# A two-layer Mamba and attention block on one core: the next sample's input moves to another buffer and is loaded later, and a store of SyncE moves two groups earlier

## The chip, the cores and the metric

The kernel runs on one core of one Trainium2 chip. The metric is the device time of one execution in microseconds (us). The core has five engines that run their own instruction lists and meet at semaphores: TensorE (PE), VectorE (DVE), ScalarE (ACT), GpSimd (POOL) and SyncE (SP), which here only issues transfers. An engine that waits at a semaphore holds back everything behind it in its own list.

## The reference

Eight samples of 384 channels by 1024 positions go through two layers. What matters here, cut down:

```python
# layer 0, per sample: u, z from one projection of the normalised x
deltaA = exp(delta[..., None] * A);  deltaBu = (delta * u)[..., None] * B     # 16 states
h = dA * h + dBu;  y = sum over states of h * C                               # forwards and backwards
y = (y + u * D) * silu(z);  x = x + res_scale * (scale_mod * (fwd + bwd) @ out_proj + local_conv_gate)
# layer 1, per sample
t = t + attention(layernorm(t))     # causal, 6 heads of 64
t = t + ffn(layernorm(t))           # 384 -> 1536 -> 384, weights from Kronecker products
```

## The kernel before

Channels lie on the partitions, in KT = 3 blocks of 128; a sample's 1024 positions lie along the free dimension. The recurrence of a sample is cut into 96 **rows**: row r is direction r // 48, state n = r % 48 // 3 and channel block k = r % 3. Three rows that share a state form a group g (32 groups). For each row ACT makes the decays (`decay`, L777), POOL the input (`input_row`, L1309: `du * b_row`), DVE scans (`scan_row`, L1140) and multiplies by the C row (`output_row`, L1148), and POOL adds the product to `y` with an accumulating transfer (`sum_row`, L1324). The B and C rows of group g are broadcast from HBM by SP in `load_rows` (L339) into one of two slots each, so b_row of group g waits until POOL has finished group g-2, and c_row until DVE has (`m1_done`, `m2_done` at 3(g-1)).

POOL holds five buffers `hb`. Its list is: input row q, then the sum of row q-2; a new input also waits for the landing of the accumulation that last used its buffer. Three extra places, q = 18 to 20, carry the skip term of the backward direction and no input row, so row 18 is place 21.

While sample b runs its recurrence (layer 0), layer 1 of sample b-1 is fitted between the rows by a plan written by hand. The plan gives each step a row, and each engine goes through its own list in that order. Layer 1's steps with rows: the first layer norm 18 to 23, projections 24 to 31, attention 32 to 61, then

```python
+ [("ctx_t", t, S1 + t // 3) for t in range(6)] + [("wo", t, S1 + 2 + t // 3) for t in range(6)]
+ [("wo_add", t, S1 + 3 + t // 2) for t in range(6)]
+ [("next_square", 0, S1 + 4), ("next_mean", 0, S1 + 4), ("next_rstd", 0, S1 + 5), ("next_norm", 0, S1 + 6)]
+ norm(1, S1 + 5, 2) + [("next_in", t, S1 + 7 + t // 2) for t in range(6)]
```

with S1 = 63, and the feed-forward part in rows 74 to 95. `next_square` to `next_in` prepare sample b+1: ACT squares its input `xnext`, PE averages the squares, ACT makes the inverse root, DVE normalises, PE projects. At a row, ACT does the row's early items (`next_square`), then the decay of row r+1, then the late ones (`next_rstd`); DVE does scan, product, then late items (`wo_add`, `next_norm`).

SP's list for a sample (L379): store the forward B and C rows to HBM, load groups 0 and 1; then for g = 2 to 33 load group g, at g = 7 store the backward B and C rows (`store_rows(b, 1)`, L334, which waits for `narrow_copies(b, 1)` of ACT, in row 18) and load the weights `k_w` and `v_w`, and then do SP's part of the plan for rows 3(g-2) to 3(g-2)+2 (`beside_rows`, L350). The load of the next sample's input (`load_next`, L311) comes at row 49, and that of the input projection `ip_w` (L367) at row 64, both as parts of this. All of SP's transfers go out on one queue (q1); POOL's accumulations have another (q0).

`xnext` is the buffer `du_f` (delta times u of the forward direction, read by POOL until row 47); the squares `xsq` are in `area2`, which also holds u of the forward direction, then the values `vtok` of attention (read by PE until its last value product), then the second layer norm's `xn2`. `du_f` holds the feed-forward's hidden values from row 77.

Seven samples (b = 1 to 7) run both layers, b = 0 layer 0 alone, and a last pass layer 1 alone. Six of them (b = 1 to 6) prepare a next sample inside the plan; b = 0 does it after its rows.

Of the kernel before, what the change touches and what calls it, by code (L numbers as in the profile page):

```python
# [24 lines left out]
NS = 16  # L25
# [9 lines left out]
ROWS = 2 * NS * KT  # L35
DROWS = NS * KT
# [21 lines left out]
NG = len(GROUPS)  # L58
# [52 lines left out]
def hybrid_block(nc, x, chan, scal, k128, k32, w_in, w_x, w_dt, w_out, wq, wk, wv, wo, fc1, fc2, pr1, pr2, kept, bc_rows, out):  # L111
    with ExitStack() as ctx:
# [30 lines left out]
        du_f = sb("du_f", [128, KT, L])  # L143
# [26 lines left out]
        def tiled(area):  # L170
            return area[:, 0:KT * L].rearrange("p (k t) -> p k t", k=KT)
# [2 lines left out]
        xnp = area0[:, :].rearrange("p (k h w) -> p k h w", k=KT, h=HH + 2)  # L174
        up = area1[:, :].rearrange("p (k t) -> p k t", k=KT)
        uc_f = tiled(area2)
        xnext, xsq, rstd = du_f[:, :, :], tiled(area2), prob
        gate = [prob[:, :], hb[4][:, :], hb[3][:, :]]
        soft = [[hb[0], hb[1], hb[2]], [prob] * KT]
        uc = [uc_f, uc_b]  # L180
# [128 lines left out]
        @block.sync  # L309
        def _(sp):  # L310
            def load_next(b):  # L311
                sp.dma_start(xnext, x[b].rearrange("(k p) t -> p k t", p=128)).then_inc(xn_in, 16)

            sp.dma_start(ip_w, w_in.rearrange("(k p) e -> p k e", p=128)).then_inc(win_in, 16)
            load_next(0)
            for dst, src in ((vec[:, :, :], chan.rearrange("(k p) v -> p k v", p=128)),
                             (consts[:, :], k128[:, 0:256]), (early[:, :], k128[:, 256:512]),
                             (small[0:1, 0:2], scal[:, :]),
                             (prob[0:KI, 0:2 * C], k32[:, :]),
                             (small[0:12, 2:3], fc2[:, :]),  # L320
                             (small[0:12, 3:4], pr2[:, :]),
                             (xp_w[:, :, :], w_x.rearrange("(k p) e -> p k e", p=128)),
                             (dt_w[0], w_dt[:, :]), (dt_w[1], w_dt[:, :]),
                             (fc_raw[0:KI, :], fc1[:, :]), (fc_raw[KI:2 * KI, :], fc1[:, :]),
                             (fc_raw[2 * KI:3 * KI, :], fc1[:, :]), (fc_raw[3 * KI:4 * KI, :], fc1[:, :]),
                             (pr_w[:, :, :], pr1.rearrange("(f p) i -> p f i", p=128))):
                sp.dma_start(dst, src).then_inc(consts_in, 16)

            def load_weight(dst, src, landed):
                sp.dma_start(dst[:, :, :], src.rearrange("(k p) e -> p k e", p=128)).then_inc(landed, 16)  # L330

            load_weight(op_w, w_out, op_in)

            def store_rows(b, d):  # L334

                sp.wait_ge(xd_evac, at(4, b, 2 * d + 2))
                sp.dma_start(bc_rows[d], bc_raw[d]).then_inc(bc_out[d], 16)

            def load_rows(b, g):  # L339

                d, n, s = g // NS, g % NS, g % 2
                sp.wait_ge(m1_done, at(ROWS, b, KT * (g - 1)))
                if g in (0, NS):
                    sp.wait_ge(bc_out[d], at(16, b, 16))
                sp.dma_start(b_row[s][:, :], bc_rows[d, n:n + 1, :].broadcast_to([128, L])).then_inc(b_in[s], 16)
                sp.wait_ge(m2_done, at(ROWS, b, KT * (g - 1)))
                sp.dma_start(c_row[s][:, :], bc_rows[d, NS + n:NS + n + 1, :].broadcast_to([128, L]))\
                  .then_inc(c_in[s], 16)

            def beside_rows(kind, n, b, more):  # L350

                a = b - 1
                if (kind, n) == ("proj", 5):
                    sp.wait_ge(pj_ready, at(NPJ, a, 6))
                    if not alone(b):
                        load_weight(op_w, w_out, op_in)
                elif (kind, n) == ("scores", LAST[NH - 2] + 2):

                    sp.wait_ge(s_ready, at(NG, a, LAST[NH - 2] + 1))
                    load_weight(o_w, wo, o_in)  # L360
                elif (kind, n) == ("ctx_t", 0) and not alone(b) and not more:
                    sp.wait_ge(s_ready, at(NG, a, NG))
                    load_weight(v_w, wv, v_in)
                elif (kind, n) == ("ctx_t", 5) and more:

                    sp.wait_ge(ct_evac, at(6, a, 6))
                    sp.dma_start(ip_w, w_in.rearrange("(k p) e -> p k e", p=128)).then_inc(win_in, 16)  # L367
                elif (kind, n) == ("wo", 5) and not alone(b) and not more:
                    sp.wait_ge(wo_ready, at(6, a, 6))
                    load_weight(k_w, wk, k_in)  # L370
                elif (kind, n) == ("scores", 16) and more:

                    sp.wait_ge(m1_done, at(ROWS, b, DROWS))
                    load_next(b + 1)
                elif (kind, n) == ("mlp_add", 1):
                    sp.wait_ge(x2_ready, at(2, a, 2))
                    sp.dma_start(out[a].rearrange("(k p) t -> p k t", p=128), xa[:, :, :]).then_inc(out_dma, 16)

            def iteration(b, layer0, layer1, more):  # L379
                if layer0:  # L380

                    sp.dma_start(kept[b], x[b]).then_inc(kept_set, 16)

                    store_rows(b, 0)
                    load_rows(b, 0)
                    load_rows(b, 1)
                    if layer1:
                        sp.wait_ge(op_ready, at(6, b, 0))
                        load_weight(q_w, wq, q_in)
                    for g in range(2, NG2 + 2):  # L390
                        if g < NG2:
                            load_rows(b, g)
                        if g == 7:
                            store_rows(b, 1)
                            if layer1:
                                load_weight(k_w, wk, k_in)
                                load_weight(v_w, wv, v_in)
                        if g == NS + 2 and more and not layer1:
                            sp.wait_ge(m1_done, at(ROWS, b, DROWS))
                            load_next(b + 1)  # L400
                        for r in range(KT * (g - 2), KT * (g - 1)):
                            for kind, n in beside(r, layer1, more):
                                beside_rows(kind, n, b, more)

                    sp.wait_ge(da_ready, at(ROWS, b, ROWS))
                    for k in range(KT):
                        sp.wait_ge(kept_add[k], at(16, b, 16))
                    sp.dma_start(xres[:, :, :], kept[b].rearrange("(k p) t -> p k t", p=128)).then_inc(kept_in, 16)
                    if not more:
                        sp.wait_ge(op_ready, at(6, b, 6))  # L410
                        load_weight(q_w, wq, q_in)
                else:
                    for kind, n in ALONE:
                        beside_rows(kind, n, b, more)

            for b in range(NB + 1):
                iteration(b, b < NB, b > 0, b < NB - 1)
            sp.wait_ge(out_dma, 16 * NB)
            sp.wait_ge(win_in, 16 * (NB - 1))
            sp.wait_ge(xn_in, 16 * NB)  # L420
            sp.wait_ge(kept_set, 16 * NB)
            sp.wait_ge(kept_in, 16 * NB)
            sp.wait_ge(q_in, 16 * NB)
            sp.wait_ge(k_in, 16 * NB)
            sp.wait_ge(v_in, 16 * NB)
            sp.wait_ge(op_in, 16 * NB)
            sp.wait_ge(o_in, 16 * NB)
# [315 lines left out]
        def _(act):  # L743
# [126 lines left out]
            def item(kind, n, b, early):  # L870
# [111 lines left out]
                        act.copy(rr[:, c * HALF:(c + 1) * HALF], pW[0:KI, 3, :]).then_inc(r_evac, 1)  # L982
                elif kind == "next_square" and early:
                    act.wait_ge(xn_in, at(16, b + 1, 16))
                    act.wait_ge(du_ready, at(6, b, 3) if not isinstance(b, int) or b >= 0 else 0)
                    act.wait_ge(pv_done, at(NG, b, 0))
                    for k in range(KT):
                        act.activation(xsq[:, k, :], xnext[:, k, :], ACT.Square).then_inc(sq_ready, 1)  # L988
                elif kind == "next_rstd" and not early:

                    act.wait_ge(ms_ready, at(2, b + 1, 2))
                    act.wait_ge(tr_ready, at(2 * NG, b, 0))
                    act.activation(rstd[:, :], pT, ACT.Ln, bias=eps6).then_inc(ms_log, 1)
                    act.wait_ge(ms_log, at(1, b + 1, 1))
                    act.activation(rstd[:, :], rstd[:, :], ACT.Exp, scale=-0.5).then_inc(rstd_ready, 1)
                elif kind == "next_in" and not early:
                    copy_u(b + 1, n)
# [420 lines left out]
```

## Time and profile before

| | us |
|---|---|
| median of 3 runs | 4634.02 |
| lowest and highest of them | 4626.85, 4640.89 |
| the profiled execution, its own time | 4626.85 |
| its span, first to last instruction | 4625.1 |
| DVE busy | 3660.9 (79%) |
| PE busy | 3441.6 (74%) |

The span lies 1.75 us inside the execution's own time. A sample takes about 540 us; the sample shown below is b = 3, and rows of the trace are given at its times from the start of the span. The times of a row of the recurrence can be counted off from DVE's scans: b = 3's row 0 starts at 1646.43, row 18 at 1720.35, row 66 at 1992.50.

### The profile page before, as it was taken

What the parts mean: (1) busy time and instruction counts of PE and PEld (TensorE: products, weight loads), DVE (VectorE), ACT (ScalarE), POOL (GpSimd) and SP (SyncE); (2) the same over time, 40 slices, a digit from 0 to 9 for tenths busy, and PEclk for the clock granted to TensorE, in tenths of its full rate; (3) what the DMA queues carried; (4) which work ended last, traced back from release to release, by engine and by line L of the source; (5) the groups of instructions that cost most, each with busy time, mean ns of one, the idle gap of its engine ahead of it and who ended that gap; (6) DMA issues with size and microseconds to landing.
All of it is one profiled execution on the core that took longest, in us unless ns stands there. A gap on an engine that the chain in (4) does not pass through costs nothing.

```text
span 4625.1 us, 40268 instructions
## 1 busy us (share of the span) xinstructions
PE 3441.6 (74%) x11610; PEld 1751.9 (38%) x11626; DVE 3660.9 (79%) x2793; ACT 2462.0 (53%) x3459; POOL 2572.7 (56%) x1628
## 2 busy tenths in 40 slices
PE   6400778878788778877788787887788787886897
PEld 2100335523365224632256233652346322562372
DVE  5999777889688987889878897889878898689221
ACT  3433456564465555655466545656556564665362
POOL 1888365674565665565756645666655657567000
PEclk9655889988899789988899888987889888997998
DMA  3999586877777886777958777688867779679100
GB/s 89 228 239 244 124 202 146 200 175 191 164 170 183 196 204 150 170 187 177 228 136 194 182 185 179 158 199 196 190 159 165 180 188 225 139 169 211 48 6 14
DMA packets 224022, 785.09 MB, mean 170 GB/s; under 512 B 25292, under 2 KB 40958, under 8 KB 223518
## 3 DMA queue, kind: packets, MB, share of 16 engines
q0 software_dynamic: 117504, 427.87, 48.0%
q1 hardware_dynamic: 106270, 354.32, 23.5%
q8 instruction: 106, 1.74, 0.2%
q14 instruction: 142, 1.16, 0.1%
HBM read 339.60 MB, written 39.85 MB: 82 GB/s over the span
## 4 chain that ended last, share of the span: by engine, by line
PE 45%; DVE 24%; issue 13%; ACT 9%; DMA 5%; POOL 3%; DVEq 0%; ACTq 0%; SPq 0%; POOLq 0%
DVE pBC L1145 15%; PE pW L449 9%; PE pW L636 9%; PE pW L558 8%; DMA y<-hb 5%; PE pW L525 3%; POOL hb L1321 3%; PE pW L491 3%; PE pW L613 3%; ACT pt L943 2%; PE pW L574 2%; PE pW L469 2%; DVE hb L1113 2%; PE pW L693 1%; DVE hb L1154 1%
## 5 line engine op out<-in xcount | busy, mean ns | idle before, releaser
L1145 DVE TENSOR_TENSOR_SCAN pBC<-pBC,hb 128x1024 f32<-128x1024 f32 x768 | 1757.5, 2288 | 274.2 <-ACT pBC L783 171.7
L1335 POOL DMA_DIRECT2D y<-hb x792 | 746.2, 943 | 918.4 <-DVE hb L1154 840.4
L1321 POOL TENSOR_TENSOR hb<-du_f,b_row 128x1024 f32<-128x1024 f32 x384 | 994.8, 2591 | 103.4 <-DMA y<-hb 61.2
L1321 POOL TENSOR_TENSOR hb<-uc_b,b_row 128x1024 f32<-128x1024 f32 x384 | 997.3, 2598 | 59.3 <-DMA y<-hb 55.5
L1154 DVE TENSOR_TENSOR hb<-pBC,c_row 128x1024 f32<-128x1024 f32 x768 | 940.2, 1224 | 46.5 <-DVE pBC L1145 2.7
L783 ACT ACTIVATE pBC<-delta,vec 128x1024 f32<-128x1024 f32 x384 | 429.7, 1119 | 320.8 <-DVE hb L1154 320.7
L783 ACT ACTIVATE pBC<-xres,vec 128x1024 f32<-128x1024 f32 x384 | 428.6, 1120 | 308.9 <-DVE hb L1154 308.2
L636 PE MATMUL pW<-area,pt 128*128 128x64 f32 x3456 | 458.0, 289 | 137.1 <-ACT pt L943 137.1
L1189 DVE TENSOR_REDUCE stat<-pW 128x1 f32<-128x640 f32 (+7 forms) x361 | 258.3, 752 | 322.6 <-PE pW L561 322.6
L636 PEld LDWEIGHTS pW<-area,pt 128*128 128x128 f32 x3456 | 428.6, 202 | 192.8 <-ACT pt L943 184.5
L469 PE MATMUL pW<-area,xn_area 128*128 128x512 f32 x576 | 285.3, 655 | 94.5 <-DVE xa L1137 53.0
L525 PE MATMUL pW<-area,consts 128*128 128x512 f32 x192 | 108.5, 725 | 310.0 <-ACT area L988 248.0
L943 ACT COPY pt<-pW 128x512 f32<-128x512 f32 x378 | 206.2, 588 | 180.2 <-PE pW L574 179.9
L953 ACT ACTIVATE prob<-pW,stat 128x640 f32<-128x640 f32 (+7 forms) x361 | 267.5, 753 | 29.1 <-DVE stat L1189 29.1
L558 PE MATMUL pW<-area,w_ko 128*128 128x512 f32 (+3 forms) x540 | 239.2, 570 | 37.3 <-ACT w_ko L868 19.3
L574 PE MATMUL pW<-consts,prob 128*128 128x128 f32 x1512 | 214.2, 285 | 53.5 <-ACT xn_area L857 53.5
L491 PE MATMUL pW<-area,v_w 128*128 128x512 f32 x512 | 236.4, 621 | 11.9 <-DVE xa L1220 9.9
L693 PE MATMUL pW<-du_f,pr_w 128*32 128x512 f32 x384 | 219.8, 720 | 30.0 <-ACT du_f L977 30.0
L857 ACT ACTIVATE xn_area<-pW,stat 128x64 f32<-128x64 f32 x384 | 102.4, 311 | 230.2 <-DVE stat L1200 154.2
L574 PEld LDWEIGHTS pW<-consts,prob 128*128 128x128 f32 x1512 | 174.0, 149 | 124.8 <-issue 124.8
L469 PEld LDWEIGHTS pW<-area,xn_area 128*128 128x128 f32 x576 | 119.0, 210 | 260.4 <-issue 165.9
L558 PE MATMUL pW<-area,v_w 128*128 128x512 f32 (+3 forms) x542 | 206.7, 504 | 0.0
(166 smaller groups left out, 4752.0 us busy)
## 6 DMA issues: line engine op xcount, KB each, us to landing
y<-hb POOLq DMA_DIRECT2D x792, 512.0 KB, 7.2
b_row<-bc_rows SPq DMA_DIRECT2D x256, 512.0 KB, 5.9
c_row<-bc_rows SPq DMA_DIRECT2D x256, 512.0 KB, 5.3
du_f<-in_x SPq DMA_DIRECT2D x8, 1536.0 KB, 13.0
kept_residual<-in_x SPq DMA_DIRECT2D x8, 1536.0 KB, 14.0
xres<-kept_residual SPq DMA_DIRECT2D x8, 1536.0 KB, 11.9
out_x<-xa SPq DMA_DIRECT2D x8, 1536.0 KB, 8.0
kept_residual<-hb POOLq DMA_DIRECT2D x16, 512.0 KB, 5.5
```

The costliest lines, as they stand in the source:

```text
L449: mm = pe.matmul(bank, w[:, k, cols], src[:, k, toks], start=(k == 0), stop=(k == KT - 1))
L469: mm = pe.matmul(bank, ip_w[:, k, 128 * m:128 * m + 128], xnp[:, k, 1 + 16 * c:17 + 16 * c, 1:1 + WW], start=(k == 0), stop=(k == KT - 1))
L491: mm = pe.matmul(pW[:, (i + 2 - 2 * d) % 4, :], cd[m][:, 128 * j:128 * j + 128], up[:, m, off:off + HALF], start=(j == 0), stop=(j == NTAP ...
L558: pe.matmul(bank[:, lo:hi], q, kT[:, h // 2, lo - c0:hi - c0], start=True, stop=hi != end)
L574: mm = pe.transpose(prob_bank(b, half)[:, 128 * j:128 * j + 128], prob[:, half * HALF + 128 * j:half * HALF + 128 * j + 128], ident)
L636: mm = pe.matmul(pW[:, 3, DH * t:DH * t + DH], pt[:, c0 + 128 * j:c0 + 128 * j + 128], vtok[:, j, DH * h:DH * h + DH], start=(j == 0), sto ...
L783: act.activation(pBC[r % 2][:, :], delta[d][:, k, :], ACT.Exp, scale=vec[:, k, V_A + n:V_A + n + 1]).then_inc(da_ready, 1)
L943: act.copy(pt[:, half * HALF:(half + 1) * HALF], prob_bank(b, half)).then_inc(pt_ready, 1)
L1145: dve.tensor_tensor_scan(flow(d, buf), flow(d, buf), flow(d, hb[slot(r)][:, :]), 0.0, ALU.mult, ALU.add).then_inc(scan_done, 1)
L1154: dve.tensor_tensor(hb[slot(r)][:, :], pBC[r % 2][:, :], c_row[g % 2][:, :], ALU.mult)\
L1321: pool.tensor_tensor(hb[q % NHB][:, :], du[d][:, k, :], b_row[g % 2][:, :], ALU.mult)\
L1335: pool.dma_start(y[:, k, :], hb[q % NHB][:, :], accum_op=ALU.add).then_inc(y_in[k], 16)
```

## The change

Three edits. First, the roles of two buffers are swapped: `xnext` goes to `area2` and `xsq` to `du_f`. `area2` is free later than `du_f`, so the load of the next input moves within the plan from row 49 to row 63 and now waits for the last value product; `next_square` waits for POOL's row 47 in place of the value products. Second, in b = 0, which has no attention beside it, that load moves from group 18 to the start of the rows. Third, in SP's list the store of the backward B and C rows, with the loads of `k_w` and `v_w` behind it, moves from after the load of group 7 to after the load of group 5; this holds for every sample.

```diff
-        xnext, xsq, rstd = du_f[:, :, :], tiled(area2), prob
+        xnext, xsq, rstd = tiled(area2), du_f, prob
...
-                elif (kind, n) == ("scores", 16) and more:
-
-                    sp.wait_ge(m1_done, at(ROWS, b, DROWS))
+                elif (kind, n) == ("ctx_t", 0) and more:
+
+                    sp.wait_ge(pv_done, at(NG, a, NG))
                     load_next(b + 1)
...
                     load_rows(b, 1)
+                    if more and not layer1:
+
+                        sp.wait_ge(du_ready, at(6, b, 3))
+                        sp.wait_ge(yd_ready, at(6, b, 3))
+                        load_next(b + 1)
...
                     for g in range(2, NG2 + 2):
                         if g < NG2:
                             load_rows(b, g)
-                        if g == 7:
+                        if g == 5:
                             store_rows(b, 1)
                             if layer1:
                                 load_weight(k_w, wk, k_in)
                                 load_weight(v_w, wv, v_in)
-                        if g == NS + 2 and more and not layer1:
-                            sp.wait_ge(m1_done, at(ROWS, b, DROWS))
-                            load_next(b + 1)
...
                 elif kind == "next_square" and early:
                     act.wait_ge(xn_in, at(16, b + 1, 16))
-                    act.wait_ge(du_ready, at(6, b, 3) if not isinstance(b, int) or b >= 0 else 0)
-                    act.wait_ge(pv_done, at(NG, b, 0))
+                    act.wait_ge(m1_done, at(ROWS, b, DROWS) if not isinstance(b, int) or b >= 0 else 0)
```

## Rows read from the trace of the kernel before

**Rows 1.** The page's busy time by engine: share of the span, instructions.
```profile
PE 3441.6 (74%) x11610; PEld 1751.9 (38%) x11626; DVE 3660.9 (79%) x2793; ACT 2462.0 (53%) x3459; POOL 2572.7 (56%) x1628
```

**Rows 2.** The page's groups: busy us, mean ns | idle before, releaser.
```profile
L1145 DVE TENSOR_TENSOR_SCAN pBC<-pBC,hb 128x1024 f32<-128x1024 f32 x768 | 1757.5, 2288 | 274.2 <-ACT pBC L783 171.7
```

**Rows 3.** The waits of all engines: total us, times, longest us.
```profile
DVE pBC L1145 <- POOL hb L1321: 101.7, 29, 6.5
```

**Rows 4.** Timeline of SP, groups 5 to 7 of sample 3: start, length.
```profile
1692.33 0.32 SPq L347 DMA_DIRECT2D c_row<-bc_rows  x1
1696.70 0.32 SPq L345 DMA_DIRECT2D b_row<-bc_rows  x1
...
1718.53 0.32 SPq L337 DMA_DIRECT2D bc_rows<-pt  x1
1718.89 1.28 SPq L330 DMA_DIRECT2D w_ko<-in_wk  x1
1720.21 1.78 SPq L330 DMA_DIRECT2D v_w<-in_wv  x1
```

**Rows 5.** Timeline of ACT there: the copy that the store waits for.
```profile
1717.51 1.00 ACT L756 COPY pt<-pW 32x1024 f32<-32x1024 f32 x1
```

**Rows 6.** Timeline of POOL there: last sums before row 18, its input.
```profile
1714.91 1.77 POOL L1335 DMA_DIRECT2D y<-hb  x2 [2.05 <-DVE hb L1154]
1717.90 2.34 POOL L1321 TENSOR_TENSOR hb<-du_f,b_row 128x1024 f32<-128x1024 f32 x1 [1.23 <-DMA y<-hb]
```

**Rows 7.** Timeline of DVE there: the scans of rows 18 and 19.
```profile
1720.35 2.30 DVE L1145 TENSOR_TENSOR_SCAN pBC<-pBC,hb 128x1024 f32<-128x1024 f32 x1 [5.74 <-POOL hb L1321]
...
1725.50 2.30 DVE L1145 TENSOR_TENSOR_SCAN pBC<-pBC,hb 128x1024 f32<-128x1024 f32 x1 [1.53 <-POOL hb L1321]
```

**Rows 8.** Landing of POOL's three accumulations issued 1711.99 to 1715.81 (L1335).
```profile
DMA to landing us min/median/max: 5.8/8.1/10.3
```

**Rows 9.** Landing of the b_row load issued at 1728.65, behind v_w.
```profile
DMA to landing us min/median/max: 10.2/10.2/10.2
```

**Rows 10.** Landing of all 256 b_row loads.
```profile
DMA to landing us min/median/max: 3.9/5.9/17.0
```

**Rows 11.** Transfers by kind: count, KB each, median us from issue to landing.
```profile
xn_area<-in_w_in SPq DMA_DIRECT2D x7, 1152.0 KB, 14.6
w_qp<-in_w_out SPq DMA_DIRECT2D x8, 576.0 KB, 3.8
...
v_w<-in_wv SPq DMA_DIRECT2D x8, 576.0 KB, 15.8
```

**Rows 12.** Landing of the eight loads of the next input (L312), 1536 KB each.
```profile
DMA to landing us min/median/max: 8.9/13.0/18.0
```

**Rows 13.** Timeline of SP at rows 65 and 66 of sample 3.
```profile
1992.61 0.32 SPq L347 DMA_DIRECT2D c_row<-bc_rows  x1
1992.98 0.46 SPq L367 DMA_DIRECT2D xn_area<-in_w_in  x1
```

**Rows 14.** Timeline of ACT there: the squares, then the decay of row 68.
```profile
1993.67 2.93 ACT L988 ACTIVATE area<-du_f 128x1024 f32<-128x1024 f32 x3
1996.51 1.10 ACT L783 ACTIVATE pBC<-xres,vec 128x1024 f32<-128x1024 f32 x1
```

**Rows 15.** Timeline of DVE there: the scan of row 68; next_norm after row 69.
```profile
2002.61 2.29 DVE L1145 TENSOR_TENSOR_SCAN pBC<-pBC,hb 128x1024 f32<-128x1024 f32 x1
...
2014.65 3.79 DVE L1232 SCALAR_TENSOR_TENSOR area<-du_f,vec,prob 128x1024 f32<-128x1024 f32 x3 [2.65 <-ACT prob L995]
```

**Rows 16.** Timeline of PE there: wo and its pause before, next_mean, ln_mean.
```profile
1988.72 18.33 PE L449 MATMUL pW<-area,w_ko 128*128 128x512 f32 x36 [3.51 <-ACT area L964]
2006.89 5.31 PE L525 MATMUL pW<-area,consts 128*128 128x512 f32 x12
2012.04 5.31 PE L525 MATMUL pW<-xa,consts 128*128 128x512 f32 x12
```

**Rows 17.** Engines in a stretch, busy us; the column after POOL is TensorE's granted clock.
```profile
1988.00:1994.00 6.00, 5.28 (x7) 2.21 (x8) 5.96 (x4) 3.07 (x4) 5.62 (x5) 0.50 1.06 243
```

## The prediction

> **What bounds the kernel now.** I read the busy shares first: DVE has 79% and PE 74% [rows 1], so neither is the bound by itself and the order of the rows decides stage by stage. Then the groups: 768 scans of 2.29 us, with 274 us of idle before them, most of it waiting for ACT's decays [rows 2]; and the list of waits, in which DVE stands behind POOL's inputs for 101.7 us in 29 pieces, the longest 6.5 [rows 3]. Then I went through sample 3 row by row, at the two places that the change touches, since a transfer's cost lies only in what waits for it. In rows 0 to 23 DVE's list runs with few gaps, those of [rows 7] the largest, and what follows (layer norm, projections, attention) starts from DVE's row 20 and hangs on it. So a delay of DVE in row 18 or row 68 is a delay of the sample unless something behind it had slack.
>
> **The change, part by part.**
>
> *Buffers swapped.* Sizes and instructions stay the same; the squares and the normalisation read and write other SBUF tiles: 0. The order in which the new roles overlap (squares in `du_f` read by next_mean before the hidden values come, the input in `area2` read before `xn2` is written) is the plan's own order, so no wait is added there.
>
> *The store two groups earlier (all 8 samples).* SP reaches the store after group 5's c_row, issued at 1692.33 [rows 4]. The store needs ACT's copy of row 18, which ends at 1718.51 [rows 5]. So the store can't move: it goes out at 1718.53 as before. What moves is what is behind it in SP's list. The b_row load of group 6 went out at 1696.70 [rows 4] and now comes after the store and the two weight loads, whose issue ends at 1720.21 + 1.78 = 1721.99. c_row of group 6 and both rows of group 7 follow, also late, but they land in order and are needed later than the first.
>
> Who waits: POOL's input of row 18 needs that b_row. It started at 1717.90 [rows 6], and DVE's scan of row 18 already sat idle 5.74 us for it [rows 7]. There is no cover left: every us by which the b_row lands after 1717.90 is a us of DVE. When does it land?
>
> - Earliest: 1722.0 plus the shortest landing of any b_row load, 3.9 [rows 10] = 1725.9, that is 8.0 late.
> - Latest: behind the weights at the pace they had. v_w took about 16 us from its issue (median 15.8 [rows 11]), and the b_row behind it landed at 1728.65 + 10.2 = 1738.9 [rows 9]: 21.0 late.
> - The pace then came from sharing with POOL's accumulations, which filled the window. Now POOL stands still in row 18; its last accumulation before that went out at 1715.8 and landed after 10.3, at 1726.1 [rows 6, 8]. From then on SP's queue is alone. A weight load of the same 576 KB took 3.8 us in all in the quiet attention stretch [rows 11]. I put k_w's landing at 1726, v_w's 2 to 3 us after it and the b_row's 1.5 after that: about 1730, that is 12.1 late. It is nearer to the earliest end, because what made the latest end is gone.
>
> Row 19's own wait of 1.53 us for POOL [rows 7] is swallowed by this, since POOL then runs ahead. So 12.1 - 1.5 = 10.6 us a sample for the seven with weights (ends 6.5 and 19.5): 7 x 10.6 = 74. In sample 0 there are no weights: the b_row goes out at what would be 1718.9 in sample 3, behind the store and beside the last accumulation: landing at 1726.4, 8.5 - 1.5 = 7. Together **+81**.
>
> What does the Trainium skill say of this? Its page "DMA: Bandwidth & Descriptors", section "Queues, rings and completion order", has each DMA engine take turns between the queues that have work, and take descriptors of one queue in ring order. By that rule the weights' 15.8 us is a price for two queues, and a lone queue is about twice as fast, which is the side that I chose; by the row alone the term would be the latest end, 7 x 19.5 + 7 = 144.
>
> What would hide it: nothing on DVE. PE uses the time for ln_mean, but ln_mean did not hold DVE up. Layer norm, projections and attention start from DVE's row 20, so they start later by the same amount. k_w and v_w go out at the same moment as before, so no gain comes from them. The row loads that are missing from the queue in rows 12 to 17 may let POOL's accumulations land a us or two earlier, and ACT's copy end that much earlier: included in the range only.
>
> *The input load from row 49 to row 63 (samples 1 to 6).* SP does its part for rows 63 to 65 after the c_row of group 23, which waits for DVE's row 65 and went out at 1992.61; the load of ip_w followed at 1992.98 [rows 13]. The new wait, for the last value product (row 61), is long met by then. So the input load takes ip_w's place at 1992.98, and ip_w comes half a us behind it. ACT wants the input for the squares at 1993.67, and behind the squares stands the decay of row 68, at 1996.51 [rows 14]; DVE scans row 68 at 2002.61 [rows 15]. Landing L after issue, the squares run from 1993.0 + L for 2.93 us, the decay takes 1.1, and the scan starts at 1997.0 + L.
>
> L: the eight loads took 8.9 to 18.0, median 13.0 [rows 12], mostly in the thin traffic of attention. ip_w, with three quarters of the bytes, took a median of 14.6 [rows 11] at this very place. I take L = 16, between that and 18. Then the scan of row 68 starts at 2013.0, 10.4 late. Rows 68 and 69 take 3.5 us each and 1.5 us of wo_add between them, so next_norm can start at 2013.0 + 3.5 + 1.5 + 3.5 + 0.7 (its memsets) = 2022.2; it had started at 2014.65 after 2.65 us of idle for the inverse root [rows 15]. PE's next_mean, which ran at 2006.89 [rows 16], now starts with the squares at 2011.9; at the old 5.3 us, and 2.2 for the root, the root is there at 2019.4 and DVE doesn't wait. So DVE loses 10.4 and gets 2.65 back: 7.6. PE stands idle for 5 us before next_mean. After its pause of 3.51 us before 1988.72 [rows 16] the granted clock was 0.50 (1.2 GHz) from 1988 to 1994 [rows 17]; if the same happens here, next_mean and ln_mean take some 3 us more and end at 2025, still before next_norm ends at 2026: I add 0.4. So 8.0 a sample, 6 x 8.0 = **+48**. Ends: L = 13 gives 4.6 (x 6 = 27), L = 18 with 3 us of clock gives 12.6 (76). ip_w now lands after the input, at about 2017, and is wanted at 2026. The b_row of group 24 is behind both, wanted by POOL's row 72 at about 2030. Both are hidden; if L were above 22 they would not be.
>
> Where it was, in attention, PE sets the pace and DVE had room, so taking the load away from there gives nothing.
>
> *Sample 0's load at the start of the rows.* Its waits (du of three blocks, three skips) are met in row 0. It is 1536 KB in front of b_row of group 2, needed about 15 us later: 0 to 3 us lost once. On the other side it leaves row 51, where it had taken the 18.0: 0 to 3 won. **0**.
>
> **Sum.** 74 + 7 + 48 + 0 = 129 us on the profiled execution's own 4626.85: **4756 us**. That execution is the fastest of the three and 7 below their median; by the median the sum would be 4763. Within 0.3% (14 us) a measurement of this kernel can't tell a change from none.
>
> **The rivals.**
>
> 1. *The weights keep their crowded pace.* The b_row of group 6 lands 21 us late in place of 12. For it: the measured row behind v_w [rows 9]. Against: the accumulations that shared the engines stop. 144 + 48 = 192: 4819 us.
> 2. *The row load doesn't stay behind the weights.* Its own landing counts from its issue, the median 5.9 [rows 10]: 1727.9, 10.0 late, 8.5 a sample, 60 + 7 + 48 = 115: 4742 us. Against: the load behind v_w took 10.2 [rows 9]. The same page and section of the Trainium skill says that completion on such a queue is not first in, first out.
> 3. *The input load is hidden.* It would have to land before ACT's decay makes DVE late: 1997.0 + L under 2002.6 plus the 2.65 of slack, so L under 8.3. The shortest measured is 8.9, at the kernel's start. Then only the store costs: +81, 4708 us.
> 4. *Not slower: the queue's relief pays.* Four row loads leave rows 12 to 17 and 1536 KB leave attention, POOL's accumulations land earlier, and its inputs stop holding DVE up: at most the 101.7 us of [rows 3], so down to 4525. It decides only if the b_row of group 6 lands by 1717.9, that is, if the store goes out by some 1712; its copy ends at 1718.5 [rows 5], and nothing in the change takes 6 us out of ACT's list. And if the row-18 wait didn't appear at all, the input load would still cost 27 or more.
>
> **How the numbers follow.** Forecast with both waits at about my sizes 0.66, rival 1 0.12, rival 2 0.10, rival 3 0.08, rival 4 0.04. The predicted time is the forecast's, 4756. The range goes from under rival 3 to near rival 1: 4690 to 4815. Only rival 4 isn't slower by over 0.3%: faster 0.02, same 0.02, slower 0.96.
>
> **What the changed kernel's profile would show.** SP: c_row of group 5, then a pause of some 26 us, the store, k_w, v_w and four row loads close together. DVE: an idle of about 16 to 18 us before the scan of row 18, released by POOL, and none before row 19; POOL idle before row 18's input, released by the b_row transfer. Sample 0: some 13 us there. ACT: an idle of 13 to 15 us before the squares (L988 before), released by the input's transfer; DVE idle 10 before row 68 on the decay, and none before next_norm. Scans of rows 32 to 62 unchanged. I am wrong if b_row lands much later than 12 us after the start that POOL had before (accumulations weren't what slowed the weights), if L is near 13 or above 20, or if PE or ACT had slack behind these places that takes the delay back.

## The result: 2.8% slower, 123 us

The changed kernel took 4760.4 us (median of 4 runs, 4754.2 to 4781.8), the kernel before 4637.4 on the same chip. The ratio is 1.0277, 95% interval 1.0239 to 1.0316, so +123 us by the medians. The two profiled executions have spans of 4748.2 and 4625.1: 123.1 us between them, which is what the traces can explain.

The page after, busy time by engine. DVE is busy for 8 us more and PE for 11, so all but 8 of the 123 us are idle time of DVE, as the order of the rows suggested [rows 1].

```profile
PE 3452.2 (73%) x11626; PEld 1752.1 (37%) x11626; DVE 3668.8 (77%) x2793; ACT 2460.6 (52%) x3459; POOL 2577.3 (54%) x1628
```

The waits after: DVE stands 172.1 us behind POOL in place of 101.7 [rows 3], and two waits are new, each for a transfer: the third and the fourth line. The eight times of the third are the eight samples, the six of the fourth the six that load a next input inside the plan. The first line was 171.7 us before [rows 2]; the decay of row 68, which comes behind the squares in ACT's list, is nearly all that it gained.

```profile
DVE pBC L1146 <- ACT pBC L785: 235.9, 55, 12.1
DVE pBC L1146 <- POOL hb L1322: 172.1, 17, 16.5
POOL hb L1322 <- DMA b_row<-bc_rows: 93.4, 8, 12.0
ACT du_f L989 <- DMA area<-in_x: 92.1, 6, 16.6
```

**Row 18 of sample 3 after.** Timeline of SP: the c_row of group 5, then 23 us of nothing, then the store, both weights and, from 1759.23, four row loads. The same instructions stand in [rows 4].

```profile
1733.97 0.32 SPq L347 DMA_DIRECT2D c_row<-bc_rows  x1
1757.09 0.32 SPq L337 DMA_DIRECT2D bc_rows<-pt  x1
1757.45 0.43 SPq L330 DMA_DIRECT2D w_ko<-in_wk  x1
1757.92 1.27 SPq L330 DMA_DIRECT2D v_w<-in_wv  x1
1759.23 1.42 SPq L345 DMA_DIRECT2D b_row<-bc_rows  x1
```

The timeline of POOL there, then that of DVE. POOL waits 11.75 us for the b_row and starts 0.1 us after its landing; DVE's wait before row 18 is 16.23 in place of 5.74 [rows 7], and that before row 19 is gone.

```profile
1770.05 2.33 POOL L1322 TENSOR_TENSOR hb<-du_f,b_row 128x1024 f32<-128x1024 f32 x1 [11.75 <-DMA b_row<-bc_rows]
```

DVE:

```profile
1772.48 2.30 DVE L1146 TENSOR_TENSOR_SCAN pBC<-pBC,hb 128x1024 f32<-128x1024 f32 x1 [16.23 <-POOL hb L1322]
...
1776.03 2.29 DVE L1146 TENSOR_TENSOR_SCAN pBC<-pBC,hb 128x1024 f32<-128x1024 f32 x1
```

Landing of that b_row load: 10.7 us.

```profile
DMA to landing us min/median/max: 10.7/10.7/10.7
```

**Row 68 of sample 3 after.** The timeline of SP, to compare with [rows 13]:

```profile
2039.48 0.32 SPq L347 DMA_DIRECT2D c_row<-bc_rows  x1
2039.84 0.53 SPq L312 DMA_DIRECT2D area<-in_x  x1
2040.42 0.54 SPq L367 DMA_DIRECT2D xn_area<-in_w_in  x1
```

That of ACT, the squares, as in [rows 14]:

```profile
2056.29 2.95 ACT L989 ACTIVATE du_f<-area 128x1024 f32<-128x1024 f32 x3 [15.68 <-DMA area<-in_x]
```

That of DVE, the scan of row 68 and next_norm, as in [rows 15]:

```profile
2060.27 2.30 DVE L1146 TENSOR_TENSOR_SCAN pBC<-pBC,hb 128x1024 f32<-128x1024 f32 x1 [11.19 <-ACT pBC L785]
...
2069.14 1.22 DVE L1233 SCALAR_TENSOR_TENSOR area<-area,vec,prob 128x1024 f32<-128x1024 f32 x1
2070.28 4.56 DVE L1233 SCALAR_TENSOR_TENSOR area<-area,vec,prob 128x1024 f32<-128x1024 f32 x2
```

That of PE, next_mean and ln_mean, as in [rows 16]:

```profile
2059.29 7.05 PE L527 MATMUL pW<-du_f,consts 128*128 128x512 f32 x12 [6.46 <-ACT du_f L989]
2066.17 5.31 PE L527 MATMUL pW<-xa,consts 128*128 128x512 f32 x12
```

The input takes ip_w's place in the queue, lands 16.4 us later, and squares, decay and scan follow on its heels. The landing of all eight loads of the input after:

```profile
DMA to landing us min/median/max: 7.0/16.2/17.3
```

**Where the 123 us are.** The starts of the 768 scans can be subtracted, trace from trace. Rows 17 to 20 took 65.2 us more over samples 1 to 7 together, and 7.9 more in sample 0. Rows 66 to 75 took 62.6 us more in samples 1 to 6. Rows 20 to 66 took 7.3 us less in samples 1 to 7, and the rows of sample 0 after its 20th 6.0 less. The stretches between the samples took 0.8 more. That is 123.2.

### The profile page after: what moved, and what is told of

Same layout as the page of the kernel before. It is cut to its first block, busy times and chain, and to the rows that moved or that the text cites. A ratio compares the mean times of both kernels' runs of the same rounds, so it can differ in the third digit from the quotient of the medians.

```text
span 4748.2 us, 40285 instructions
## 1 busy us (share of the span) xinstructions
PE 3452.2 (73%) x11626; PEld 1752.1 (37%) x11626; DVE 3668.8 (77%) x2793; ACT 2460.6 (52%) x3459; POOL 2577.3 (54%) x1628
## 4 chain that ended last, share of the span: by engine, by line
PE 40%; DVE 25%; issue 17%; ACT 7%; POOL 6%; DMA 5%; DVEq 0%; ACTq 0%; SPq 0%; POOLq 0%
DVE pBC L1146 15%; PE pW L638 8%; PE pW L560 8%; PE pW L451 7%; POOL hb L1322 5%; PE pW L615 3%; DMA y<-hb 2%; PE pW L493 2%; PE pW L471 2%; ACT pt L945 2%; DMA area<-in_x 2%; DVE hb L1114 2%; PE pW L576 2%; PE pW L527 2%; PE pW L695 1%
## 5 line engine op out<-in xcount | busy, mean ns | idle before, releaser
L1336 POOL DMA_DIRECT2D y<-hb x792 | 763.6, 967 | 1005.2 <-DVE hb L1155 951.4
L1322 POOL TENSOR_TENSOR hb<-du_f,b_row 128x1024 f32<-128x1024 f32 x384 | 1018.5, 2661 | 148.2 <-DMA b_row<-bc_rows 93.4
L527 PE MATMUL pW<-du_f,consts 128*128 128x512 f32 x192 | 109.6, 731 | 296.6 <-ACT du_f L989 280.3
## 6 DMA issues: line engine op xcount, KB each, us to landing
area<-in_x SPq DMA_DIRECT2D x8, 1536.0 KB, 16.2
xres<-kept_residual SPq DMA_DIRECT2D x8, 1536.0 KB, 11.8
```

The lines of the kernel that those rows point to most:

```text
L1322: pool.tensor_tensor(hb[q % NHB][:, :], du[d][:, k, :], b_row[g % 2][:, :], ALU.mult)\
L1336: pool.dma_start(y[:, k, :], hb[q % NHB][:, :], accum_op=ALU.add).then_inc(y_in[k], 16)
```

## The experiments

Except where said, "before" in a ratio is the kernel before on the same chip. A range in brackets is the 95% interval.

**One edit at a time.** First the store's move alone.

```diff
-                        if g == 7:
+                        if g == 5:
```

> The kernel before with the store's move alone (group 7 to group 5). If the two edits' costs simply add, as the prediction has it, this one shows the delay of row 18 that the changed kernel showed, about 9 us a sample after row 19, and the time rises by 65 to 75 us. If the moved input load is the whole cost and the store only shifts idle time about, the time rises by less than 30 us.

Ratio 1.0148 [1.0131, 1.0165]: 4708.6 against 4640.5 us, +68. Rows 17 to 20 took 64.9 us more in samples 1 to 7 and 4.3 more in sample 0; rows 66 to 75 took 0.1 less. The row-18 term is the store's, and all of it.

Then the other two edits alone, with the store at group 7.

> The changed kernel with the store back at group 7: the buffers swapped and the input load moved, alone. If the costs add: DVE idle 11 us before the scan of row 68 in six samples, DVE idle 5.7 us before row 18 as in the kernel before, time up by 50 to 60 us. If the input load only looked costly because the rows were already late from row 18, the idle before row 68 shrinks and the time rises by less than 30 us.

Ratio 1.0120 [1.0101, 1.0139]: 4699.4 us, +59. The idle before row 68 was 9.2 to 11.8 us in the six samples (sample 3's below), the idle before row 18 was 5.8 to 6.5. Rows 66 to 75 took 59.6 us more. So 68 + 59 = 127 against 123 measured for both: they add, and neither hides in the other. The timeline of ACT in sample 3, the squares:

```profile
2034.59 2.95 ACT L989 ACTIVATE du_f<-area 128x1024 f32<-128x1024 f32 x3 [16.07 <-DMA area<-in_x]
```

That of DVE, the scan of row 68:

```profile
2038.57 2.30 DVE L1146 TENSOR_TENSOR_SCAN pBC<-pBC,hb 128x1024 f32<-128x1024 f32 x1 [11.57 <-ACT pBC L785]
```

**What makes the b_row late: the weights?** The store at group 5, the weights left behind.

```diff
                         if g == 5:
                             store_rows(b, 1)
+                        if g == 7:
                             if layer1:
                                 load_weight(k_w, wk, k_in)
                                 load_weight(v_w, wv, v_in)
```

> The store at group 5 alone, with the loads of k_w and v_w left at group 7, behind the row loads of groups 6 and 7. Theory of the prediction: the two weight loads in front of b_row are most of its lateness; then b_row lands about 6 us after its issue, row 18's delay falls from 9 to about 3 us a sample and the time is up by about 30 us. Rival: a row load behind the store, in a burst of four row loads and beside POOL's last accumulations, is slow anyway (in sample 0 of the changed kernel, which has no weights, it took 9.9 us); then the delay falls only to 7 or 8 us a sample and the time is up by 50 to 60 us.

Ratio 1.0072 [1.0050, 1.0094]: 4674.9 us, +34 in place of +68. Rows 17 to 20: 28.7 us more in place of 64.9. So the two weight loads are 36 of the 65, a little over 5 us a sample. In sample 3 the b_row came 7.5 us after its issue, where with the weights in front it took 10.7 from an issue that was itself 1.8 later. The timeline of SP:

```profile
1722.34 0.32 SPq L337 DMA_DIRECT2D bc_rows<-pt  x1
1722.70 0.42 SPq L345 DMA_DIRECT2D b_row<-bc_rows  x1
```

That of POOL, row 18's input:

```profile
1730.32 2.33 POOL L1322 TENSOR_TENSOR hb<-du_f,b_row 128x1024 f32<-128x1024 f32 x1 [6.76 <-DMA b_row<-bc_rows]
```

That of DVE, row 18's scan:

```profile
1732.75 2.30 DVE L1146 TENSOR_TENSOR_SCAN pBC<-pBC,hb 128x1024 f32<-128x1024 f32 x1 [11.25 <-POOL hb L1322]
```

The landing of that b_row load:

```profile
DMA to landing us min/median/max: 7.5/7.5/7.5
```

The other 29 us remain although in SP's list nothing but the store is left between ACT's copy and the b_row. Is it the three row loads right behind that share the queue? In the next kernel SP waits after group 6's b_row until it has landed.

```diff
                 sp.dma_start(b_row[s][:, :], bc_rows[d, n:n + 1, :].broadcast_to([128, L])).then_inc(b_in[s], 16)
+                if g == 6:
+                    sp.wait_ge(b_in[s], at(16 * NS, b, 16 * (g // 2 + 1)))
```

> The store at group 5 and the weights left at group 7, and SyncE waits for the landing of group 6's b_row before it issues anything more. Before this edit b_row landed 7.5 us after its issue with three more row loads behind it. If the row loads behind it share the queue and slow it, it lands after 5 to 6 us and row 18's delay falls by about 2 us a sample (time down by 10 to 15 us against the kernel with the weights back). If the store and POOL's accumulations in front of it are what slows it, its landing stays at 7 to 7.5 us and the time doesn't fall; it may rise, as c_row of the same group now comes later.

Ratio 1.0065 [1.0045, 1.0084]: 4669.8 us against 4638.8, +31 in place of +34, and the intervals overlap. The b_row of sample 3 landed after 6.9 us in place of 7.5, the idle before row 18 fell from 11.2 to 10.6, and rows 17 to 20 took 28.0 us more in place of 28.7. The loads behind are worth half a us, so the first theory of that expectation is wrong and the second near: the landing fell a little under its 7 us. How the 6.9 us divide between the store in front and the accumulations in flight on POOL's queue no run shows. The landing of that b_row load:

```profile
DMA to landing us min/median/max: 6.9/6.9/6.9
```

The timeline of DVE, row 18's scan:

```profile
1741.70 2.30 DVE L1148 TENSOR_TENSOR_SCAN pBC<-pBC,hb 128x1024 f32<-128x1024 f32 x1 [10.58 <-POOL hb L1324]
```

**Does it depend on which group stands behind the store?** Store and weights at group 6.

```diff
-                        if g == 7:
+                        if g == 6:
```

> The kernel before with the store and the two weight loads moved by one group, from 7 to 6. Theory: what costs is b_row of the very next group, which is wanted at once; behind a store at group 6 stands group 7's b_row, which is wanted only at row 21, some 12 us later, so its late landing is covered. Idle before row 18 at or under the 5.7 us of before, none at row 21, time within 10 us of before. Rival: any row load behind the store and the weights costs its lateness: a wait for POOL of 3 us or more at row 21 in seven samples, time up by 20 us or more.

Ratio 1.0042 [1.0023, 1.0061]: 4657.4 against 4638.8 us, +19, nearly the rival's 20; the theory is wrong. Idle before row 18 fell to 4.5 to 5.0 us, which is a gain of 14.4 us in rows 17 to 20. But row 21 waited 3.5 to 6.2 us in the seven samples, on the b_row of group 7. The timeline of SP in sample 3:

```profile
1723.40 1.94 SPq L345 DMA_DIRECT2D b_row<-bc_rows  x1
```

That of POOL, row 21's input:

```profile
1739.45 2.33 POOL L1321 TENSOR_TENSOR hb<-du_f,b_row 128x1024 f32<-128x1024 f32 x1 [9.13 <-DMA b_row<-bc_rows]
```

That of DVE, row 21's scan:

```profile
1741.89 2.30 DVE L1145 TENSOR_TENSOR_SCAN pBC<-pBC,hb 128x1024 f32<-128x1024 f32 x1 [5.41 <-POOL hb L1321]
```

The landing of that b_row load:

```profile
DMA to landing us min/median/max: 16.0/16.0/16.0
```

The load was to be covered by the three rows in between. But here the rows go on, POOL's accumulations share the engines, and a load behind the same weights took 16.0; in the changed kernel, where POOL issues no more of them and the last is in flight, it took 10.7. The traffic of the two queues between issue and landing (packets, MB, share of the engines), in the changed kernel:

```profile
q1 hardware_dynamic: 1032, 2.06, 52.1%
q0 software_dynamic: 262, 0.94, 51.4%
```

And with the store at group 6:

```profile
q0 software_dynamic: 540, 1.96, 67.2%
q1 hardware_dynamic: 1065, 2.13, 37.5%
```

SP's own queue, q1, had nearly the same 2.1 MB to move both times; POOL's moved 1.96 MB in place of 0.94. That answers the question on which the prediction had to choose: the crowded pace is the accumulations' doing.

**Is it the time of issue that makes the input late?** Swapped buffers, store at group 7, and the load issued one group earlier.

```diff
-                elif (kind, n) == ("ctx_t", 0) and more:
+                elif (kind, n) == ("scores", NG) and more:
 
                     sp.wait_ge(pv_done, at(NG, a, NG))
                     load_next(b + 1)
```

> The kernel with the swapped buffers and the store at group 7, and the input load issued at row 61 in place of row 63, which puts it one group of rows (about 10 us) earlier in SyncE's list; its wait for the last value product is the same. If the time of issue is the cause: landing after about 16 us, idle before the scan of row 68 under 2 us, time within 15 us of the kernel before. If the swapped buffers cost by themselves, or the load is slower among the denser rows, 20 us or more remain.

4624.2 us (median of 10 runs) against 4640.5: ratio 0.9972 [0.9955, 0.9988], 16 us less, just outside the 15 that I had allowed. In sample 3 the load goes out 10 us ahead of row 66, ACT still waits 4.17 us for it, but the scan of row 68 starts without idle. The landing is as slow as ever (median 15.3), and the six samples lost nothing (rows 66 to 75: 2.3 us less). So neither the swapped buffers nor the slow landing costs anything by itself; the issue after row 65 does. Where the gain of 0.3% comes from is not shown: the span of the profiled execution is only 1.9 us below that of the kernel before. The mean granted clock of the ten runs was 0.851, that of the kernel before 0.849. The timeline of SP:

```profile
1979.48 0.45 SPq L312 DMA_DIRECT2D area<-in_x  x1
```

That of ACT, the squares:

```profile
1994.87 2.95 ACT L989 ACTIVATE du_f<-area 128x1024 f32<-128x1024 f32 x3 [4.17 <-DMA area<-in_x]
```

That of DVE, the scan of row 68:

```profile
1999.09 2.29 DVE L1146 TENSOR_TENSOR_SCAN pBC<-pBC,hb 128x1024 f32<-128x1024 f32 x1
```

**Sample 0's load alone**, with the buffers swapped for sample 0 only:

```diff
+        def xnext(nb):
+            return tiled(area2) if isinstance(nb, int) and nb == 1 else du_f[:, :, :]
...
                     load_rows(b, 1)
+                    if more and not layer1:
+                        sp.wait_ge(du_ready, at(6, b, 3))
+                        sp.wait_ge(yd_ready, at(6, b, 3))
+                        load_next(b + 1)
```

> The kernel before with the buffers swapped and the input load at the start of the rows for sample 0 alone; samples 1 to 6 and the store as before. The prediction had 0 for this (3 lost at row 6, 3 won at row 57). The changed kernel's trace showed 3 to 6 us won and nothing lost. If so: no wait at row 6, none at row 57 (2.8 before), time 3 to 6 us under the kernel before. If the gain of 0.3% of the kernel with the input load at row 61 came from here, the whole 13 us show up.

Ratio 0.9999 [0.9990, 1.0008]. In the trace sample 0's rows took 6 us less, as in the changed kernel: the wait at row 57 is gone and nothing was lost at row 6. The total doesn't show it, and it is not where the 0.3% of the kernel with the load at row 61 came from.

**Two attempts at a faster kernel**, both from the one with the input load at row 61. One moves the weights behind group 8's row loads; the other does this and puts the store at group 6. The first expectation's "as the last" means the second kernel.

> As the last, but with the store at group 7 as before: only the weights move, from group 7 to group 8. Row 18's idle stays 5.7 to 6.5 us; row 19's wait of 1.3 us falls to under 0.5 in the seven samples with weights: up to 7 us under the kernel with the input load at row 61, or nothing that can be measured.

Ratio 0.9973 [0.9961, 0.9985]: no different from the kernel it builds on. Row 19's wait stayed, up to 2.2 us.

> Swapped buffers and input load at row 61, store at group 6, the two weight loads behind group 8's row loads. Theory: with group 7's row loads and the weights out of rows 12 to 18, POOL's accumulations land in 4.5 us in place of 6 to 8, row 18 starts 1 to 1.5 us earlier and row 19's wait of 1.3 us is gone: 2 to 3 us a sample, 15 to 25 us in all under the kernel before. The weights are wanted at rows 26 and 28, about 40 us after their new issue. Rival: the waits of rows 18 and 19 only come back at rows 20 to 22 behind the burst of row loads, and the time stays within 5 us of that with the input load at row 61.

Ratio 0.9986 [0.9974, 0.9998]: 4630.4 us, where the first attempt took 4627.9. Both theories missed. Rows 17 to 20 did take 14.9 us less in samples 1 to 7, but rows 20 to 66 took 25.5 more. The waits of rows 20 to 22 were 0.7 us at most in these samples, so they don't say where the gain went. Rows 20 to 32, where PE sets the pace, took 632.0 us in place of 604.3, at a mean granted clock of 0.81 in five of the seven samples; in the kernel before it was 0.88 in five. That asks for a look at the kernel before itself.

**The kernel before, again.**

> The kernel before, unchanged, with a second trace. If rows 20 to 32 and 32 to 57 vary by up to 6 us from sample to sample and trace to trace with the clock granted to TensorE, without any change of the kernel, the stretch from row 20 to row 32 is 82 to 91 us here too, in another pattern over the samples. If the 85 us that samples 3 to 7 had are the kernel's own, they come again, and the 88 to 91 us of other kernels are their cost.

Ratio 0.9997 [0.9986, 1.0009], and a second trace. Rows 20 to 32 took 82.0, 90.9, 85.0, 85.2, 85.4, 91.0 and 88.4 us in samples 1 to 7; in the first trace it was 90.4, 88.1 and five times 85. The engines in that stretch in samples 1 and 2 of the new trace; the column behind POOL's is the granted clock:

```profile
635.30:717.40 82.10, 63.25 (x149) 28.70 (x149) 56.67 (x37) 42.01 (x49) 42.38 (x28) 0.90 0.64 148
1173.70:1264.60 90.90, 72.61 (x149) 31.87 (x149) 56.60 (x37) 42.06 (x49) 44.02 (x30) 0.81 0.59 138
```

The same 149 matmuls are busy for 63 us at a mean grant of 0.90 and for 73 at 0.81 (1.00 is 2.4 GHz, 0.50 is 1.2). Each sample's outcome there is one of a few lengths some 3 us apart, in a pattern that differs between the two traces; the seven add up to 604.3 us in the first and 607.9 in the second.

The 7.3 us less that the changed kernel took in rows 20 to 66 lie mostly in rows 32 to 57, where it took 985.1 us. The kernel before took 991.5 there and 987.9 in its second trace, and the kernel with sample 0's load alone, whose other samples still load at row 49, took 982.3. So no effect of the change is shown there.

For the last attempt such a spread is not enough. Against the first attempt its trace gained 17 us in rows 17 to 20, and the median of 12 runs is not lower; rows 20 to 32 took 88.0 to 91.3 us in all seven samples, 632.0 together in place of 618.8. Something took the gain back. Whether an earlier arrival at row 24 makes the bad lengths more frequent was not settled.

## Why the prediction was right

The forecast was 4756 from the profiled execution's 4626.85; the changed kernel's median is 4760, and its profiled execution took 4750. Both mechanisms are the right ones, at the places named. The sizes were off in both directions.

| step | forecast | measured |
|---|---|---|
| row 18, samples 1 to 7 | 74 | 65 |
| row 18, sample 0 | 7 | 8 |
| input load, samples 1 to 6 | 48 | 63 |
| sample 0's own load | 0 | -6 |
| rows 20 to 66, samples 1 to 7 | 0 | -7 |
| sum, with the stretches between | 129 | 123 |

*The store can't move, what is behind it does.* Right in the main: it went out at the end of ACT's copy. The pause in SP was 23 us where I had written 26. Rival 4's effect was there in small: without the four row loads in rows 12 to 17, the two sums that POOL issued around the start of row 17 landed after 4.6 and 4.5 us in sample 3 in place of 8.3 and 5.8, ACT's copy ended some 3 us earlier against the rows, and with it the store. I had left this to the range. It took 3.1 us off the delay in sample 3 and 3.4 in the mean of the seven; the slower landing of the next point gave 1.4 back, and the rest of the difference is row 19's wait, which was 0.9 in the mean and not 1.5.

*The pace of the queue.* The b_row landed 12.9 us after the store's issue, where I had put 11.5, and far under the 20.4 of rival 1. The DMA engines' taking turns between queues, by the Trainium skill's page "DMA: Bandwidth & Descriptors", section "Queues, rings and completion order", agrees with the pair of 10.7 us beside 0.94 MB of POOL's queue and 16.0 us beside 1.96. Rival 2, a row load that passes the weights, is wrong: taking the weights from in front of it gave 36 us.

*Sample 0.* I had 7 and got 7.9 in the changed kernel, but 4.3 with the store alone: there the store went out in the same instant as POOL's last accumulation and the b_row landed after 7.3 us, and in the changed kernel the store went out 1 us after it and the b_row took 9.9. So half of this term hangs on something as small as that; whether it is this order is not shown.

*The landing L of the input.* Taken as 16, measured 16.2 in the median (16.4 in sample 3): right. The scan of row 68 idled 9.0 to 12.1 us; I had 10.4.

*What comes back at next_norm.* This is the step that failed. I had DVE get back its 2.65 us of idle for the inverse root [rows 15], lose 0.4 by the clock, and normalise as fast as before. The idle did go, though in the mean of the six samples it was worth 2.1. But the normalisation itself took 5.70 us in place of 3.79 in sample 3, and 1.7 us more in the mean: POOL's input for a later row, which before had ended 0.3 us after the start of the normalisation, now ran beside it, and one of the three operations took 3.37 us in place of 1.27. The clock did fall in PE's longer pause: next_mean took 7.05 us in place of 5.31, on a granted clock of 0.71 in that stretch. It cost DVE nothing: in five of the six samples the inverse root was there when DVE came to it, and in the other DVE waited 0.8 us for it, as before.

```profile
2058.00:2066.00 8.00, 6.71 (x12) 3.03 (x13) 5.69 (x5) 3.28 (x4) 1.87 (x2) 0.71 0.34 131
```

So each sample lost 10.9 by the idle before row 68, less 2.1, plus 1.7, which is 10.4 us and not 8.0. (The forecast's own terms, 10.4 less 2.65 plus 0.4, give 8.1.)

*Sample 0's load.* I had put 3 against 3; only the gain was there, and it was 6. Nothing was lost at row 6: that load landed in 7.0 us, the shortest of the eight.

*Rival 3*, the hidden input load, needed L under 8.3. No load inside the plan came near. Moved one group up it is hidden in just the way that the rival describes.

That the total is within 0.1% is in part luck, by errors of opposite sign: +15 in one term, -9, -6 and -7 in others.

## What to carry to other kernels

An issue list is a queue of its own: before an instruction is moved up past others, look at when its wait is met. If that is no earlier than its old place, it hardly moves (here 3 us), and what it was moved past is held up until then. For a load, what decides is the distance from its issue to the first reader, in us, against the landing time of that very stretch, not against the median of quiet ones: one group earlier, the same load cost nothing. When idle time before an operation is counted as slack, look at what else will run beside the operation at its new time.

## What the runs showed of the hardware

*DVE and POOL in each other's way.* In the trace before, the normalisation's operation (two operands of 128x1024 in SBUF) takes 1.27 us alone and up to 3.19 beside POOL's product. Its line in the trace before (least, median and greatest ns):

```profile
L1232 DVE SCALAR_TENSOR_TENSOR area<-du_f,vec,prob x24: 1273/1278/3191, 43.9 to 3642.9; 128x1024 f32<-128x1024 f32 x24
```

And after:

```profile
L1233 DVE SCALAR_TENSOR_TENSOR area<-area,vec,prob x24: 1220/1276/4196, 44.2 to 3756.2; 128x1024 f32<-128x1024 f32 x24
```

In the slow ones the extra time is close to the time of overlap: 1.92 us extra for 2.10 of overlap in one, 2.09 for 2.28 in another, by the starts and ends of both engines. Which of the two starts first does not settle it: sample 1's first operation after began 0.44 us before the product and took 4.20, four others began 0.45 before theirs and took 1.22. The scans, which read one operand from PSUM, took 2.28 to 2.30 us, all 768 of them, beside such products or not. The Trainium skill's page "SBUF — State Buffer", section "SBUF: two separate sides", describes it as a port pair that DVE and GpSimd lock for a whole instruction; these durations agree.

*Landing times.* The b_row loads of the changed kernel took 4.2 us at the least and 18.5 at the most. In the changed kernel four row loads issued one behind the other landed 1.2 to 1.3 us apart, while the first took 10.7; a number for "the landing" without the traffic around it says little.

*The clock's lengths.* The 82 to 91 us of rows 20 to 32 in an unchanged kernel mean that a single trace can't tell a change of some us a sample in a PE-bound stretch, while rows 17 to 20, bound by DVE, took 16.5 to 18.4 us in all samples of both traces.
